# Warm-ups of TensorE in two groups, four heads at a time in one sequence, new orders of work, and the last heads transposed alone

## The edit

- The warm-up products read a tile of ones that DVE writes with its first instruction, not the identity. There are 13 ahead of `x0` (18 before), and the three between the first two `qk` steps are gone. The ninth of them (WARM_FIRST = 8) waits until DVE has the statistics of the first rows. The wait for GpSimd's constants moves from the head of TensorE's program to `x0`.
- In item 2 the two kinds of scores (`ss`, `sx`) are computed for four heads at a time in four banks; item 3 keeps pairs in two banks.
- In item 3 the transposes back are in three steps (units 0 and 1 together, then unit 3, then unit 2, a unit being four heads), and so is the division. `at3` puts its two tiles into two banks, and the scaled copy is made by two engines at once: `tc2`/`tc3` on DVE for the first tile, and the new `td3` on ACT for the second.
- All orders of steps and most banks are new, among them the filling transposes (5, 1, 1, 3, 2, 1 before; 2, 5, 1, 4, 3 after), and which of ACT and DVE makes some of the copies.

```diff
+WARM_FIRST = 8
-SCORED = {2: 2, 3: 2}
-FLIPPED = {2: 2, 3: 2}
+SCORED = {2: 4, 3: 2}
+FLIPPED = {2: 4, 3: 2}
...
-warm0@ warm1@ warm2@ warm3@ warm4@ warm5@ warm6@ warm7@ warm8@ warm9@ warm10@ warm11@ warm12@ warm13@ warm14@ warm15@
-warm16@ warm17@ x0@0 qk0_0@1 warm18@ warm19@ warm20@ qk0_1@2 qk0_2@3 v0_0@4 sc0_0@56 sc0_1@70 v0_2@1 f0_1@2 qk0_3@3
...
-sx3_0@14 pw3_1@5 sh3_3@6 ss3_4@02 ss3_5@47 ht3_1@3 sx3_7@56 pw3_0@1 sx3_6@27 sh3_2@4 ht3_0@6 ab3_0@5 sx3_5@01 sx3_4@37
-pw3_3@4 z3@2 pw3_2@6 at2@0 ab3_1@7*1/3 ut3@3 y2@4 at3@1*0/2 ut2@2*0/1 y3@6*0/2
+warm0@ warm1@ warm2@ warm3@ warm4@ warm5@ warm6@ warm7@ warm8@ warm9@ warm10@ warm11@ warm12@ x0@0 qk0_0@1 qk0_1@2
+qk0_2@3 v0_0@4 sc0_0@56 sc0_1@70 v0_3@1 f0_1@2 qk0_3@3 pt1@4 qk0_6@6 pt2@7 pt0@2 f0_0@5 sc0_2@14 sc0_3@70 r0_0@3
...
+sx3_0@25 ss3_5@67 sh3_3@1 ab2_1@4 ht3_0@3 sx3_6@27 sx3_7@51 ht3_1@6 sh3_2@0 pw3_0@7 sx3_4@54 sx3_5@10 at2@3 z3@2
+pw3_3@6 pw3_2@7 ab3_1@5 ab3_0@3 ab3_2@0 y2@4 ut3@1 at3@26*2/4 ut2@7 y3@5*0/3
...
+        unread = probs_t[:, 0, 0, 0:P]
...
             def warm_up(n):
-                pe.wait_ge(const_ready, 2)
-                return pe.matmul(psum[:, WARM_BANK, 0:P], ident[:, :], ident[:, :], start=True, stop=True)
+                if n == WARM_FIRST:
+                    pe.wait_ge(*done("stat0"))
+                return pe.matmul(psum[:, WARM_BANK, 0:P], unread, unread, start=True, stop=True)
...
+    def queried(i):
+        return 3 if i == LAST else 2
+
+    def units_of(i, n):
+
+        return ((0, 1), (2, 3))[n] if i != LAST else ((0, 1), (3,), (2,))[n]
...
             def attention_by_channel(name, i):
-                to, = room(name)
-                pe.wait_ge(*freed(last_of(tensor_names, *(f"ab{i}_{n}" for n in range(2)))))
+                to = room(name)
+                to = [to[t][:, 0:P] for t in range(TILES)] if i == LAST else [to[0][:, t * P:(t + 1) * P] for t in range(TILES)]
+                pe.wait_ge(*freed(last_of(tensor_names, *(f"ab{i}_{n}" for n in range(queried(i))))))
                 for t in range(TILES):
-                    last = pe.transpose(to[:, t * P:(t + 1) * P], attn_q[:, t, :], ident[:, :])
+                    last = pe.transpose(to[t], attn_q[:, t, :], ident[:, :])
                 return last
...
-            pe.wait_ge(const_ready, 4)
+            pe.wait_ge(unread_ready, 1)
             for name in tensor_names:
+                if name == "x0":
+                    pe.wait_ge(const_ready, 4)
...
+                elif kind == "td":
+                    act.wait_ge(*done("scale0"))
+                    act.wait_ge(*made(f"y{LAST - 1}"))
+                    src, free = taken(act, f"at{LAST}", 1)
+                    act.activation(attn1_t[:, P:TOKENS], src[:, 0:P], ACT.Identity, bias=bv_x[:, 0:1],
+                                   scale=alpha_v[:, 0:1]).then_inc(free, 1)
...
         def _(dve):
+            dve.memset(unread, 1.0).then_inc(unread_ready, 1)
```

More of the change, by code:

```diff
@@ L37 @@
[L37 to L41, removed]
@@ L42 @@
-h3_1@4 ss2_4@03 ss2_5@67 ab2_0@2 q3_0@1 h3_0@5 pw2_3@3 q3_1@4 k3_1@7 w3@2 sh2_2@1*1/5 ss3_3@65 ss3_1@34 ss3_2@02
-sx2_4@71 sx2_5@62*6/5 ss3_0@15*1/1 sh3_1@7 pw2_2@0*0/1 sx3_3@24 sx3_2@61 ss3_6@75 sh3_0@0 ab2_1@3 ss3_7@26 sx3_1@70
-sx3_0@14 pw3_1@5 sh3_3@6 ss3_4@02 ss3_5@47 ht3_1@3 sx3_7@56 pw3_0@1 sx3_6@27 sh3_2@4 ht3_0@6 ab3_0@5 sx3_5@01 sx3_4@37
-pw3_3@4 z3@2 pw3_2@6 at2@0 ab3_1@7*1/3 ut3@3 y2@4 at3@1*0/2 ut2@2*0/1 y3@6*0/2
+warm0@ warm1@ warm2@ warm3@ warm4@ warm5@ warm6@ warm7@ warm8@ warm9@ warm10@ warm11@ warm12@ x0@0 qk0_0@1 qk0_1@2
@@ new lines @@
+qk0_2@3 v0_0@4 sc0_0@56 sc0_1@70 v0_3@1 f0_1@2 qk0_3@3 pt1@4 qk0_6@6 pt2@7 pt0@2 f0_0@5 sc0_2@14 sc0_3@70 r0_0@3
+v0_2@2 z0@5 qk0_7@4 x1@3 pt7@2 v0_1@7 pt5@0 pt4@5 qk0_4@1 r0_1@2 pt3@0 pt6@6 qk0_5@5 sc0_6@20 sc0_4@16 pv0_0@7 pv0_1@3
+sc0_5@54 sc0_7@17 pt9@6 pt13@2 pt8@3 v1_0@0 o0_0@4 qk1_5@6 pt10@2 v1_1@3 pt15@5 qk1_1@0 pt14@7 r0_3@1 r0_2@2 qk1_4@3
+pt11@5 pt12@7 qk1_0@2 pv0_2@1 pv0_3@0 sc1_1@57 sc1_0@21 o0_1@ v1_3@0 pt19@5 qk1_3@7 ut0@3 qk1_2@1 pt17@4 f1_0@0 r1_0@5
+f1_1@2 sc1_3@37 sc1_2@45 z1@1 qk1_7@0 cut0@2 v1_2@7 x2@6 pt20@5 pt16@1 qk1_6@4 pt18@2 pt23@7 pt22@6 pt21@3 q2_0@1
@@ new lines @@
+sc1_4@27 sc1_6@64 sc1_5@31 pv1_1@5 pv1_0@2 pt25@7 k2_0@3 pt27@0 h2_1@6 pt29@1 k2_1@2 pt26@4 h2_0@3 pt28@7 r1_2@1
+pt24@6 r1_1@0 q2_1@2 sc1_7@34 pv1_2@1 ss2_1@6027 o1_0@5 pt31@1 ss2_0@4203 pt30@6 ap0@1 w2@7 sh2_1@2 ht2_0@1 r1_3@6
+pv1_3@7 ss2_3@0361 ht2_1@2 o1_1@ sx2_1@4730 sh2_0@2 ut1@6 z2@5 sx2_0@7120 sh2_3@6 pw2_1@3 sx2_3@4251 x3@6 pw2_0@7
+k3_0@0 q3_0@3 ss2_2@5264 h3_0@7 h3_1@1 pw2_3@0 w3@3 q3_1@4 sh2_2@5 k3_1@2 ab2_0@1 sx2_2@6730 ss3_3@54 ss3_2@21*2/2
+ss3_1@45*4/5 ss3_0@62 sh3_1@0 pw2_2@1 sx3_2@37 sx3_3@46 ss3_7@02 sh3_0@1 ss3_6@57 ss3_4@30 sx3_1@61*6/1 pw3_1@4
@@ L52 @@
[L52 to L55, removed]
+wsh0 xh0 wsh1 wvh0 wvh1 qh0_0 qh0_1 qh0_2 wlh0 wsh3 wsh2 vc0_0 ex1 ex2 ex0 vc0_3 qh0_3 ex3 absp0 fc0_0 sg0 ex5 rc0_0
@@ new lines @@
+ex6 ex7 ex4 qh0_6 xh1 sum1 pc5 pc4 qh0_4 pc3 pc6 sg3 qh0_5 th0 sg2 sg1 qh0_7 sum0 ex8 ex9 ex12 ex13 ex11 pc9 ex10 ex15
+ex14 vc1_1 qh1_1 rc0_2 pc11 pc12 qh1_0 qh1_4 ex18 ex19 ex17 vc1_3 ex16 qh1_3 qh1_2 pc17 rc1_0 fc1_0 fc1_1 qh1_5 ex23
+ex21 ex20 th1 vc1_2 xh2 ex22 qh1_6 pc23 pc22 rw2_0 qh1_7 ex24 ex25 ex26 ex28 ex27 ex29 ge2_1 rw2_3 ge2_0 rc1_2 pc24
+rw2_2 pc28 ex31 ex30 pc31 pc30 wc2 hh2_0 rc1_3 hh2_1 es37 es39 es38 es36 es34 es33 es32 es35 bc2_1 es46 xh3 es45 es44
+th2 es47 rw3_0 ge3_1 ge3_0 wc3 bc2_3 rw3_2 rw3_3 es40 es43 es42 es41 bc2_2 es53 es52 es55 es54 es50 es51 bc3_1 es48
@@ L56 @@
+es49 hh3_0 es61 es62 es63 hh3_1 es60 es56 es59 es57 es58 zr3 bc3_3 th3 bc3_2 gc3 td3
 """.split()
 VECTOR_ORDER = """
[L59 to L67, removed]
+mask0 stat0 var0 hb0 xn0 wsl0 xl0 wsl1 wvl0 stat1 ql0_0 ql0_1 ql0_2 mx1 mx2 mx3 mx0 fc0_1 var1 pc1 pc2 ql0_3 iv0_0 pc0
@@ new lines @@
+mx5 mx6 mx7 vc0_2 mx4 xn1 zr0 mean0 iv0_1 pc7 ql0_6 scale0 rc0_1 ql0_4 vc0_1 xl1 ql0_5 gt0 mx8 mx9 ql0_7 ac0_0 mx12
+mx13 ac0_1 mx11 mx10 pc13 pc8 vc1_0 iv0_2 mx15 mx14 pc10 iv0_3 pc15 pc14 rc0_3 ql1_1 ql1_0 ac0_2 ac0_3 mx18 mx19 mx17
+mx16 ql1_4 sb0 us0 pc19 upd0 iv1_0 stat2 ql1_3 var2 ql1_2 xn2 mx23 mx20 mx21 ql1_5 mx22 zr1 cutc0 under1 gt1 tern1 xl2
+pc16 pc18 ql1_6 pc21 under0 pc20 mx24 mx25 mx27 mx26 mx28 ql1_7 mx29 iv1_1 tern0 ac1_0 iv1_2 rw2_1 pc25 pc29 pc27
+hs2_1 pc26 hs2_0 rc1_1 hv2 mx31 mx30 ac1_1 ac1_2 ms38 ms37 ms36 hn2_0 ms39 ms33 iv1_3 apc0 ms34 ms35 hn2_1 hl2_0 sa2_1
@@ L68 @@
+ms32 ac1_3 ms45 ms44 hl2_1 ms46 us1 ms47 sa2_0 upd1 wp0 stat3 sb1 var3 zr2 sa2_3 xn3 xl3 bc2_0 rw3_1 ms43 ms40 ms41
+ms42 hs3_1 hs3_0 sa2_2 hv3 nm2_0 ms55 ms54 ms52 ms53 ms50 ms48 sa3_1 ms49 ms51 hn3_0 ms62 sa3_0 ms63 ms60 ms61 hn3_1
+ms56 ms59 sa3_3 ms58 ms57 gt2 nm2_1 sa3_2 hl3_0 hl3_1 bc3_0 tc2 gt3 nm3_1 nm3_0 nm3_2 us2 tc3 upd2 us3 upd3
 """.split()
 POOL_ORDER = """
-zero0 bvc0 rstd0 wvl1 wll0 wsl3 wsl2 rstd1 wd0_0 wd0_1 wd0_2 wd0_3 wd1_0 rstd2 lnb0 wd1_1 tp2_0 st2_0 wd1_2 tp2_1
-st2_1 tp2_3 st2_3 hr2 tp2_2 st2_2 hw2_0 wd1_3 hw2_1 rstd3 tp3_1 st3_1 st3_0 tp3_2 st3_2 hr3 tp3_3 st3_3 hw3_1 hw3_0
@@ L73 @@
-xb3
+zero0 bvc0 rstd0 wvl1 wll0 wsl3 wsl2 rstd1 wd0_0 wd0_1 wd0_2 wd0_3 wd1_0 rstd2 lnb0 tp2_0 st2_0 wd1_1 wd1_2 tp2_1
+st2_1 tp2_3 st2_3 hr2 tp2_2 st2_2 hw2_0 wd1_3 hw2_1 rstd3 tp3_1 tp3_0 st3_1 st3_0 hr3 tp3_3 tp3_2 st3_3 st3_2 hw3_0
+hw3_1 xb3
 """.split()
@@ L257, in gated_blocks @@
         weighed = wqk_xt[:, :, :].rearrange("p a (b c) -> p (a b) c", c=TOKENS)
-        inv_q = sb("inv_q", [P, 2, TILES, HEADS // 2])
+        inv_q = sb("inv_q", [P, TILES, HEADS])
         attn_q = sb("attn_q", [P, TILES, D])
@@ L276, in gated_blocks @@
         const_ready = sem("const_ready")
+        unread_ready = sem("unread_ready")
         table_ready = sem("table_ready")
@@ L698, in weighed_by_query @@
                 to, = room(name)
-                for w in sorted((f"pw{i}_{2 * n + k}" for k in range(2)), key=tensor_names.index):
+                units = units_of(i, n)
+                for w in sorted((f"pw{i}_{u}" for u in units), key=tensor_names.index):
                     pe.wait_ge(*freed(w))
                 for t in range(TILES):
-                    for k in range(2):
-                        col = (2 * t + k) * P
-                        last = pe.transpose(to[:, col:col + P], weighed[:, 2 * n + k, t * P:(t + 1) * P], ident[:, :])
+                    for k, u in enumerate(units):
+                        col = (len(units) * t + k) * P
+                        last = pe.transpose(to[:, col:col + P], weighed[:, u, t * P:(t + 1) * P], ident[:, :])
                 return last
             def attention_by_channel(name, i):
-                to, = room(name)
-                pe.wait_ge(*freed(last_of(tensor_names, *(f"ab{i}_{n}" for n in range(2)))))
+                to = room(name)
+                to = [to[t][:, 0:P] for t in range(TILES)] if i == LAST else [to[0][:, t * P:(t + 1) * P] for t in range(TILES)]
+                pe.wait_ge(*freed(last_of(tensor_names, *(f"ab{i}_{n}" for n in range(queried(i))))))
```

(30 more changed lines are left out.)

6 lines of the change are left out of this document (removed).

## What the kernel has to compute

```python
xn = layernorm(x)                                   # no weights, eps 1e-5
s  = attn0(xn)    # 16 heads of 64, q/k/v 128 -> 1024, softmax, out 1024 -> 128, biases
g  = silu(relu(xn @ w1 + b1) @ w2 + b2)             # 128 -> 512 -> 128
x  = x + s * g
xn = layernorm(x)
s  = attn1(xn)    # 16 heads of 8, weights alpha * sign(W), softmax(q k^T * 8**-0.5), out 128 -> 128
h  = gelu(xn @ ternary(W_fc))                       # 128 -> 512
g  = silu(layernorm(h, ln_w, ln_b) @ ternary(W_proj))
x  = x + s * g
```

## Where the time went without the edit

| | |
|---|---|
| time, median of 3 runs | 136.44 us (136.1 to 136.46) |
| profiled execution, its own time | 135.73 us |
| its span on the slowest core (others 132.6 to 133.8) | 133.9 us |
| PE busy | 126.2 us, 94% of the span |
| DVE busy | 106.5 us, 80% |
| ACT busy | 104.4 us, 78% |
| POOL busy | 42.0 us, 31% |
| granted TensorE clock, by core | 0.993 to 1.000 |
| chain that ended last, share of PE | 87% |

### Profiler output for the unedited kernel

One profiled execution on the slowest core, in us unless ns is written; L12 is line 12 of the kernel. 1 busy time (PEld: TensorE's weight loads), 2 busy tenths in 40 slices (PEclk: granted clock), 3 DMA queues, 4 the chain that ended last, 5 costly groups with the idle time before them and its releaser, 6 DMA issues.

```text
span 133.9 us, 4452 instructions; the slowest of 8 cores (132.6 to 133.9 us)
## 1 busy us (share of the span) xinstructions
PE 126.2 (94%) x1246; PEld 100.8 (75%) x1246; DVE 106.5 (80%) x249; ACT 104.4 (78%) x291; POOL 42.0 (31%) x53
## 2 busy tenths in 40 slices
PE   3989999999999999999999999999999989998990
PEld 3979799897698967988987796777656765656670
DVE  1517999978955576998999899999977989987272
ACT  2318999999998943999999999761599995888820
POOL 6604571010000300012036088653021689330040
PEclk9999999999999999999999999999999999999999
DMA  3999970000000000000000000000000000000002
GB/s 104 210 329 311 287 251 11 0 5 0 5 0 2 0 7 0 5 0 0 2 5 5 5 0 0 2 5 0 0 7 0 0 0 5 0 10 0 0 0 78
DMA packets 2902, 5.53 MB, mean 41 GB/s; under 512 B 320, under 2 KB 1216, under 8 KB 2880
## 3 DMA queue, kind: packets, MB, share of 16 engines
q1 hardware_dynamic: 2448, 4.20, 10.4%
q10 hardware_dynamic: 432, 1.07, 3.1%
HBM read 5.00 MB, written 0.26 MB: 39 GB/s over the span
## 4 chain that ended last, share of the span: by engine, by line
PE 87%; ACT 4%; issue 3%; DVE 3%; POOL 1%; DVEq 0%; ACTq 0%; POOLq 0%
PE psum L542 11%; PE psum L518 11%; PE psum L507 10%; PE psum L473 6%; PE psum L693 5%; PE psum L597 4%; PE psum L491 3%; PE psum L495 3%; PE psum L492 3%; PE psum L659 3%; PE psum L572 3%; PE psum L680 2%; PE psum L467 2%; PE psum L468 2%; PE psum L469 2%
## 5 line engine op out<-in xcount | busy, mean ns | idle before, releaser
L862 ACT ACTIVATE probs<-psum,neg_max 128x256 f32<-128x256 f32 x64 | 29.6, 488 | 0.5 <-PE psum L518 0.3
L1087 DVE TENSOR_REDUCE neg_max<-psum 128x2 f32<-128x512 f32 x32 | 20.6, 684 | 4.1 <-ACT probs L862 2.7
L1099 DVE TENSOR_REDUCE max_wide<-psum 128x2 f32<-128x512 f32 x32 | 20.3, 680 | 0.0
L868 ACT ACTIVATE probs_t<-psum 128x512 f32<-128x512 f32 x32 | 17.0, 606 | 2.8 <-PE psum L680 2.7
L518 PE MATMUL psum<-ident,probs 128*128 128x128 f32 x128 | 17.9, 274 | 0.0
L403 POOL TENSOR_TENSOR inv_wide<-row_inv,ones 128x256 f32<-128x256 f32 x8 | 5.0, 622 | 39.3 <-DVE row_inv L1105 27.2
L518 PEld LDWEIGHTS psum<-ident,probs 128*128 128x128 f32 x128 | 14.4, 141 | 1.7 <-issue 0.9
L542 PE MATMUL psum<-probs_t,v_rows 128*32 128x256 f32 x256 | 14.8, 381 | 0.1
L800 ACT ACTIVATE probs_t<-psum 128x512 f32<-128x512 f32 x23 | 13.3, 616 | 1.5 <-PE psum L518 1.5
L862 ACT ACTIVATION_READ_ACCUMULATOR probs<-psum,neg_max 128x1 f32 x64 | 14.1, 220 | 0.0
L542 PEld LDWEIGHTS psum<-probs_t,v_rows 128*32 128x32 f32 x256 | 8.0, 110 | 5.4 <-issue 0.3
(11 more groups left out here) (202 smaller groups left out, 324.6 us busy)
## 6 DMA issues: line engine op xcount, KB each, us to landing
qk_rest_sb<-qk_rest SPq DMA_DIRECT2D x2, 256.0 KB, 7.2
wv_raw<-wv ACTq DMA_DIRECT2D x1, 512.0 KB, 7.1
wo_t<-wo SPq DMA_DIRECT2D x1, 512.0 KB, 9.9
wqk_xt<-wqk_t SPq DMA_DIRECT2D x1, 512.0 KB, 11.5
wqk_x<-wqk_rows SPq DMA_DIRECT2D x1, 512.0 KB, 12.3
wide_rows<-rows SPq DMA_DIRECT2D x1, 320.0 KB, 9.9
qk_first_sb<-qk_first ACTq DMA_DIRECT2D x1, 274.0 KB, 3.1
x_rows<-y SPq DMA_DIRECT2D x2, 128.0 KB, 5.0
```

The costliest lines, as they stand in the source:

```text
L862: last = act.activation(probs[:, h % RP, t, :], src[:, t * TOKENS:(t + 1) * TOKENS], ACT.Exp, bias=neg_max[:, h % RM, t:t + 1], accum_out= ...
L868: act.activation(to, src, ACT.Exp).then_inc(free, 1)
L1087: dve.tensor_reduce(neg_max[:, h % RM, :], src.rearrange("p (t k) -> p t k", t=TILES), AX.X, ALU.max, negate=True).then_inc(own, 1)
L1099: dve.tensor_reduce(max_wide[:, unit1(i, u) % 2, :, at], src.rearrange("p (t k) -> p t k", t=TILES), AX.X, ALU.max, negate=True).then_inc( ...
```

## Timing with the edit

Slower: a run takes 1.0% more time than it did.

The changed kernel took 137.9 us (median of 7 runs, 137.09 to 138.93), the kernel before 136.46 us (median of 7). The ratio is 1.010, 95% interval 1.0072 to 1.0127: 1.0% slower, outside the stated range of 132.5 to 135.7 us and on the other side of no change. Its profiled execution took 137.43 us with a span of 135.9 us.

The account below looks back on a forecast made before the run. The prediction took TensorE to bound the kernel at the start and for most of the way (chain of waits 87% PE). It summed 1.7 + 0.4 + 0.5 = 2.6 us, took 2.5 us off, and forecast 133.9 us, range 132.5 to 135.7.

Parts of the forecast that it names:

- 1.7 us at the start: Start of the kernel: shorter, earlier warm-ups gain 1.7 us of a possible 2.2 us, as split weights for the third `qk` step stay late.
- 0.4 us from four heads at a time: Item 2 scores: about 2 us less TensorE work, counted as 0.4 us because DVE is the limit there.
- 0.5 us at the end: Kernel end: half the last transposes and scaled copy leave the chain, division is of four heads; 0.2 + 0.15 + 0.15 us.
- The first transpose would start near 6.6 us: Start: 13 warm-ups on a DVE-filled tile end before the normalized rows are there; first transpose was at 8.84 us.
- 2.35 us to gain: Start: time said lost to warm-ups alone, from normalized rows written at 6.49 us to first transpose at 8.84 us.
- Late weights: Third `qk` step: needs split weights finished by DVE at 11.12 us; their load does not move, though ACT can round earlier.
- the strongest way to the other side: Warm-up pause leaves TensorE slow into first real products, and four banks starve the first block's tail: 137.2 us; slower given 0.09.
- a loss from four banks: First block's tail: four banks held at once starve it; with the warm-up pause this eats the start's gain and more.
- can add waits anywhere: Whole kernel: new orders of steps may add waits, so 2.5 us was taken off instead of 2.6 us.

## Looking back

### Why the prediction was wrong

Forecast was 133.9 us, from 1.7 us at the start, 0.4 us from four heads at a time and 0.5 us at the end. Measured was 137.9 us against 136.46 us, 1.0% slower. The main cause is that the metric is the slowest of eight cores, and in every profiled execution the first rows of x landed late by themselves on one to four of them (statistics at 5.2 us or later, for 3.8 to 5.0 us on the others). The eighteen warm-ups of before, a solid 5.7 to 6.9 us of work up to about 8 to 9 us, stood in front of such rows and mostly hid it; the change took that cover away, and left TensorE standing still in front of them, whereupon its clock fell to the lower level. On the slowest core of the changed kernel the first transpose came 0.6 us later than before, and the way from there to the first scores took 6.51 us instead of 4.96 us, against 0.2 us gained in all the rest: this is the 2.0 us that its span grew. A second part is a fall of the clock near the end, on some cores, seen only with the new orders of work; it costs such a core about 1.1 to 1.3 us (one lost 3.3 us).

1. **The first transpose would start near 6.6 us, since the warm-ups would end before the rows are there. This step failed.** It was read from one core, the one with the earliest rows of all eight (statistics at 3.81 us; the others 4.19 to 5.99 us). In the same trace of before, the normalized rows of another core were ready only at 8.66 us, and its transpose started at 8.81 us: there was no 2.35 us to gain on it. With the change, the core whose statistics started at 4.40 us had its first transpose at 7.23 us and ended at 131.6 us, 1.4 us earlier than before; the core whose statistics started at 6.71 us had it at 9.54 us and ended at 135.9 us, 2.0 us later than before. The forecast was about right for an undisturbed core and was given for a time which no undisturbed core sets. Late weights took a little too, as the forecast had allowed for: on a core with rows at 4.09 us TensorE waited 0.97 us ahead of the third `qk` step, since the transfer of those weights had held up ACT for 1.36 us.

2. **The pause between the groups was named as the strongest way to the other side, and priced at 137.2 us together with a loss from four banks.** For the banks no loss was found: with the old warm-ups put back, the scores cut into pairs again made the kernel no faster (ratio to the kernel before 1.0026, and 0.9998 with four at a time), so that the 137.2 us lie near the 137.9 us in part by luck. The pause is real. With the first rows made late on purpose, a core with two groups of warm-ups (statistics at 6.82 us) stood still for 2.5 us, then worked at a granted clock of 0.50, which is the lower of TensorE's two levels, 1.2 of 2.4 GHz, from 8 to 14 us, and ended at 135.7 us; with 26 unbroken warm-ups and statistics at 6.87 us a core stayed at 1.00 and ended at 134.2 us. Beside each other in ordinary executions: 136.0 us (statistics at 6.91 us, whole change) and 134.5 us (7.19 us, the old warm-ups put back). So on these pairs late rows meeting a pause cost 1.5 us more than late rows alone. It is not so on every core. Of the cores with their statistics at 5.2 us or later, seven of ten with two groups ran the first products of `qk` at 0.21 us each instead of 0.12 us, and one of eight with the old warm-ups (statistics at 6.96 us, a stop of 1.74 us, 136.1 us). The Trainium skill, "TensorE: Matmul & The Clock Gate", Part 1, says that the throttled clock is the default and that activity lifts it; the pair with rows made late agrees, with 0.50 after the stop and 1.00 after unbroken work.

3. **Unbroken work is not enough by itself.** With 20 unbroken warm-ups the kernel took 137.0 us, ratio 0.9978 (0.9927 to 1.0029) to the one before on the same chip: cores whose statistics started at 6.32 and 7.33 us still stopped for 1.65 and 1.9 us before the first transpose, fell to 0.51 and 0.65, and ended at 135.0 and 137.1 us. What counts is whether the work reaches up to the rows of the latest core. When all rows were made late, up to 9.05 us, even 26 unbroken warm-ups left the kernel as slow as two groups did (140.2 and 141.55 us, beside 140.46 and 139.25 us).

4. **Four heads at a time were to give 0.4 us and the new end 0.5 us. In the changed kernel both gave next to nothing.** From the first scores to the end, undisturbed cores took 119.9 to 120.0 us before, and 119.9 to 120.3 us with the whole change. Only with the old warm-ups put back is there a gain, 119.5 to 119.8 us: 0.5 us at most for four heads, the new end and the new orders together. Why it is gone with the early start was not looked for. Four at a time did shorten their group of products from 2.9 to 2.0 us, but DVE was busy 9.89 of 10 us in that stretch, as the prediction had said of before (9.99), so even 0.4 us was too much: cut into pairs again, the cores took 119.7 to 119.9 us from the first scores on, against 119.65 and 119.75 us on the same chip. At the end, from the last copy of the weighed values to the last projection, it was 3.28 us and is 3.26 us. The scaled copy is shorter (0.46 us for 0.55), but the division went from two rounds on DVE to three, 1.49 to 1.58 us in all, and the last of them still ends 1.54 us after that copy (1.53 before). The halves were subtracted from the chain without asking whether the pieces ahead of them queue on one engine.

5. **New orders "can add waits anywhere": 0.1 us of the sum of 2.6 us was held back for it, and what they brought was of another kind.** They added no wait on an undisturbed core. They made TensorE's stretch from 108 to 111 us sparser, 2.40 us busy of 3 for 2.89 before, and on some cores the granted clock falls to 0.50 right after it. Two cores of one execution with first scores at 11.69 and 11.68 us ended at 132.7 us with that fall and at 131.6 us without it. Over all traces 15 of 64 cores with the new orders showed it between 110 and 125 us, and none of 24 with the orders of before, so the fall goes with the new orders. That the sparser stretch is what brings it on is argued, not shown; cutting the fours into pairs again left one such core of eight.

6. **How the loss divides stays open.** On one chip: whole change 1.0099 (1.0057 to 1.0141), new orders with the old warm-ups 1.0067 (1.0009 to 1.0125), new warm-ups with the old orders 1.0056 (0.9988 to 1.0123). On another chip the same two halves were level with the kernel before (0.9998 and 1.002). The half with the new warm-ups and the old orders also has a wait of its own: after 14 us, seven of its sixteen profiled cores waited 0.3 to 2.1 us for weights that an early start meets before they have landed, and with the whole change one of sixteen did (0.4 us), so the halves need not add up. The intervals neither tell the halves apart nor show the second one as a loss by itself. What the traces show is that each fall comes on some cores only; in the profiled executions of the whole change the slowest core had the early one (135.9 and 136.0 us), and no core had both.

### What to carry to other kernels

Work that stands in front of a transfer whose landing varies from core to core is cover: before it is cut, read from every core, not from the page's one, when the data is there, because the slowest core sets the time. Keep TensorE busy until the latest core's rows are ready, or the wait can be paid twice, once as itself and once as a clock at the lower level (1.5 us more here). A piece taken off the last chain counts only if the engine ahead of it has no more pieces in its queue than it had.

### What the runs showed of the hardware that was not expected

- The first rows of x, 128 KB and first in their queue, were there between 3.8 and 6.0 us on the eight cores of one execution of before, and as late as 7.3 us in others (start of their statistics). One place further back in the queue, behind 256 KB of weights, it was 6.1 to 9.1 us on the 16 cores of two executions.
- The same stop has not the same effect on every core: after a stop of 2.12 us, and a second of 0.84 us, the granted clock was 0.64, 0.50 and 0.72 in the three stretches of 3 us from 8 to 17 us, and after one of 1.65 us it was 0.51 from 11 to 14 us; after stops of 1.48 and 1.53 us on two other cores it stayed at 1.00. Near the end of the kernel it fell, at 110.7 us, with no stop longer than 0.5 us in the 3 us before it.
- The record of the granted clock does not show all. Two cores of the changed kernel at a granted clock of 1.00 throughout 8 to 11 us ran the same product of 256 columns in 0.42 us (core 3, whose warm-ups had paused for 0.7 us) and in 0.28 us (core 7):

```profile
9.81 0.42 PE L502 MATMUL psum<-xt_high,qk_low_w 128*128 128x256 f32 x1
```

```profile
9.10 0.28 PE L502 MATMUL psum<-xt_high,qk_low_w 128*128 128x256 f32 x1
```

  On core 3 these products followed each other at 0.21 us up to 13 us, on core 7 at 0.12 us. Core 3 ended at 134.3 us, so a disturbed core is found by its durations, where the record of the clock has nothing. The same page of the Trainium skill warns, under the caveats of its Part 1, that the recorded events of the clock gate have been seen to be unreliable; this pair agrees.
- With the old warm-ups put back, on one chip all four cores of a die showed a granted clock of 0.81 at 17 to 20 us at the same time. The Trainium skill, on the same page under the peak-current limiter of Part 1, gives 13/16 (0.81) for a whole die under dense products on three or more cores; this trace agrees, while in three other traces of that chip two of the four cores show 0.81, and in those of the other chips none does.
